# A graph network's elementwise operations over all nodes: 8 of 25 tiles given from VectorE to GpSimd

**Trace summary.** The page is one execution under the profiler, slowest core; times in us unless marked ns, Lnnn a source line. Parts: engine busy times, 40 slices in busy tenths (PEclk is TensorE's granted clock), DMA queues, the critical chain, the costliest instruction groups (busy, mean ns, idle before and its releaser), DMA issues. The chain is left out here.

```text
span 4958.1 us, 72083 instructions
## 1 busy us (share of the span) xinstructions
PE 1993.8 (40%) x10841; PEld 1637.2 (33%) x10841; DVE 3388.9 (68%) x12441; ACT 1327.6 (27%) x3455; POOL 2762.2 (56%) x2864
## 2 busy tenths in 40 slices
PE   1000000000034444334444344443597686896883
PEld 1000000000024444223333233332376475575673
DVE  6651888888868888666666666666465566565664
ACT  0210111111123333201111011110265364464562
POOL 1465656666147777057776077774175374472672
PEclk9999999999965555555555655555799898897996
DMA  1011333333124444133333033332265463562661
GB/s 39 21 9 32 46 45 45 45 46 44 13 62 94 94 94 94 34 94 105 105 104 93 31 107 105 105 105 58 92 187 131 121 188 88 166 188 60 189 175 39
DMA packets 458116, 432.56 MB, mean 87 GB/s; under 512 B 285203, under 2 KB 362796, under 8 KB 457427
## 3 DMA queue, kind: packets, MB, share of 16 engines
q0 software_dynamic: 117728, 289.15, 24.5%
q1 hardware_dynamic: 340214, 141.76, 11.8%
HBM read 377.66 MB, written 52.93 MB: 87 GB/s over the span
## 5 line engine op out<-in xcount | busy, mean ns | idle before, releaser
L1669 POOL DMA_INDIRECT rows<-table,sources x1344 | 1296.9, 965 | 845.4 <-issue 395.1
L1717 PE MATMUL ps<-pv,ident 128*128 128x136 f32 (+1 forms) x2688 | 717.3, 447 | 1033.3 <-DVE pv L1818 1032.5
L2214 POOL DMA_INDIRECT rows<-table,sources x768 | 735.2, 957 | 697.4 <-DMA sources<-source_ranks 475.0
L1717 PEld LDWEIGHTS ps<-pv,ident 128*128 128x128 f32 x2688 | 612.6, 326 | 1133.6 <-DVE pv L1818 1133.6
L1087 POOL DMA_INDIRECT stage<-table,slot x520 | 501.5, 964 | 328.8 <-DMA slot<-slots 160.7
L903 PE MATMUL ps<-ident,htile 128*128 128x128 f32 x250 | 50.0, 348 | 1372.5 <-ACT htile L878 1362.3
L903 PEld LDWEIGHTS ps<-ident,htile 128*128 128x128 f32 x250 | 38.2, 181 | 1382.4 <-ACT htile L878 1365.0
L1682 ACT ACTIVATE pv<-dif 128x16 f32<-128x16 f32 x336 | 77.9, 232 | 1389.2 <-DVE dif L1806 1380.0
L1784 DVE TENSOR_TENSOR prod<-rows,stage 128x512 f32<-128x512 f32 x224 | 155.1, 692 | 361.0 <-issue 247.1
L2235 PE MATMUL ps<-stage,query_now 128*128 128x400 f32 x768 | 305.1, 524 | 82.7 <-ACT query_now L2328 82.6
L2411 DVE TENSOR_TENSOR prod<-rows,stage 128x512 f32<-128x512 f32 x192 | 132.9, 692 | 185.9 <-issue 148.6
(11 more groups left out here) (484 smaller groups left out, 5603.1 us busy)
## 6 DMA issues: line engine op xcount, KB each, us to landing
x_all<-edge_bias SPq DMA_DIRECT2D x192, 400.0 KB
rows<-table,sources POOLq DMA_INDIRECT x2112, 2.8
edge_bias<-stage SPq DMA_DIRECT2D x28, 800.0 KB
table<-stage SPq DMA_DIRECT2D x150, 128.0 KB
sources<-source_ranks SPq DMA_DIRECT2D x528, 2.0 KB
stage<-table,slot POOLq DMA_INDIRECT x520
slot<-slots SPq DMA_DIRECT2D x336, 4.0 KB, 1.7
slot<-slots SPq DMA_DIRECT2D x192, 2.0 KB
```

Source lines behind the costliest of these rows:

```text
L1669: G.indirect_dma_start(out=rows[:, j, r, 0:table.shape[1]], out_offset=None, in_=table, in_offset=bass.IndirectOffsetOnAxis(ap=sources[:, ...
L1717: mm = nc.tensor.matmul(ps[:, j % 2, 0:W], ident[:, :], pv[:, j, r, 0:W], start=(r == 0), stop=(r == RANKS - 1))
L2214: G.indirect_dma_start(out=rows[:, j, r, 0:table.shape[1]], out_offset=None, in_=table, in_offset=bass.IndirectOffsetOnAxis(ap=sources[:, ...
```

**Old kernel.**

- time, median of 3 runs: 4957.18 us (4956.03 to 4963.12)
- the profiled execution's own time: 4959.89 us
- its span in the profile: 4958.1 us
- VectorE busy: 3388.9 us (68%)
- GpSimd busy: 2762.2 us (56%)
- TensorE matmul busy: 1993.8 us (40%)
- ScalarE busy: 1327.6 us (27%)

**Reference program.**

```python
x = x + _L0_gnn_ref(h, edge_index)                       # h = relu(layernorm(x)) before each
x = x + _L1_gnn_ref(h, ...)                              # GAT: softmax over edges, + bias, + x, layernorm
x = x + _L2_gnn_ref(h, ...)                              # 2 layers, below
x = x + _L3_gnn_ref(h, ...)                              # 4 layers of attention over the edges
# layer 1, after the sums over the edges
out = out.reshape(n, H * C) + bias
y = x + out
# layer 2, after the sums over the edges
out = jax.ops.segment_sum(msg, tgt, num_segments=n).reshape(n, HID)
x_r = h @ Wskip + bskip
beta = jax.nn.sigmoid(jnp.concatenate([out, x_r, out - x_r], axis=-1) @ Wbeta)
h = beta * x_r + (1.0 - beta) * out
h = jax.nn.relu(gamma * (h - mu) * jax.lax.rsqrt(var + EPS) + beta_bn) + h_res   # mu, var over the nodes
```

**Change tried.** A new helper, `shared_block`, runs a list of operations on two engines: VectorE does tiles 0 to 16 of each, GpSimd tiles 17 to 24. Each engine waits for its own operation before the next one; the two meet at the end of the block. The 27 two-input operations over all tiles go there: the sums into `x_all` after layers 1 and 2, three operations after the loop of layer 1, and eleven in each of layer 2's two layers. Reductions, small operations and the last one with `scalar_tensor_tensor` stay in `vector_block`s, so that 13 blocks more are run. The function's core:

```diff
+SHARED_VECTOR_TILES = 17
+        def shared_block(*steps):
+            with nc.Block() as block:
+                @block.vector
+                def _(dve):
+                    for step in steps:
+                        vec_op(step(V, slice(0, SHARED_VECTOR_TILES)))
+
+                @block.gpsimd
+                def _(pool):
+                    for step in steps:
+                        pool_did.need(pool, pool_did.did(step(G, slice(SHARED_VECTOR_TILES, T))))
+
         def add_to_x(what):
-            vector_block(lambda: V.tensor_tensor(x_all[:, :, :], x_all[:, :, :], what, ALU.add))
+            shared_block(lambda e, t: e.tensor_tensor(x_all[:, t, :], x_all[:, t, :], what[:, t, :], ALU.add))
...
-            lambda: V.tensor_tensor(heads_of(ta[:, :, :]), sums[:, :, :, 0:C], spread(qe[:, :, :], 3, C), ALU.mult),
-            lambda: V.tensor_tensor(ta[:, :, :], ta[:, :, :], spread(vec["L1_bias"][:, :], 1, T), ALU.add),
-            lambda: V.tensor_tensor(ta[:, :, :], ta[:, :, :], h_all[:, :, :], ALU.add))
+            lambda: V.reciprocal(qe[:, :, :], qe[:, :, :]))
+        shared_block(
+            lambda e, t: e.tensor_tensor(heads_of(ta[:, t, :]), sums[:, t, :, 0:C], spread(qe[:, t, :], 3, C), ALU.mult),
+            lambda e, t: e.tensor_tensor(ta[:, t, :], ta[:, t, :], spread(vec["L1_bias"][:, :], 1, t.stop - t.start), ALU.add),
+            lambda e, t: e.tensor_tensor(ta[:, t, :], ta[:, t, :], h_all[:, t, :], ALU.add))
...
+            size = lambda t: t.stop - t.start
+            shared_block(
+                lambda e, t: e.tensor_tensor(heads_of(tb[:, t, :]), spread(We.rearrange("p (h c) -> p h c", h=HEADS), 1, size(t)),
+                                             spread(sums[:, t, :, C + 1], 3, C), ALU.mult),
+                lambda e, t: e.tensor_tensor(heads_of(tb[:, t, :]), heads_of(tb[:, t, :]), sums[:, t, :, 0:C], ALU.add),
+                lambda e, t: e.tensor_tensor(heads_of(ta[:, t, :]), heads_of(tb[:, t, :]), spread(qe[:, t, :], 3, C), ALU.mult),
+                lambda e, t: e.tensor_tensor(tb[:, t, :], ta[:, t, :], spread(col[:, 0, :], 1, size(t)), ALU.mult))
+            vector_block(
                 lambda: V.tensor_reduce(gate, tb[:, :, :], X, ALU.add),
                 lambda: V.tensor_tensor(gate, gate, gate2, ALU.add))
...
+            shared_block(
+                lambda e, t: e.tensor_tensor(tb[:, t, :], skip[:, t, :], ta[:, t, :], ALU.subtract),
+                lambda e, t: e.tensor_tensor(tb[:, t, :], tb[:, t, :], spread(gate[:, t], 2, D), ALU.mult),
+                lambda e, t: e.tensor_tensor(tb[:, t, :], tb[:, t, :], ta[:, t, :], ALU.add))
...
+            shared_block(
+                lambda e, t: e.tensor_tensor(ta[:, t, :], tb[:, t, :], spread(col[:, 2, :], 1, size(t)), ALU.subtract),
+                lambda e, t: e.tensor_tensor(tb[:, t, :], ta[:, t, :], ta[:, t, :], ALU.mult))
...
+            shared_block(
+                lambda e, t: e.tensor_tensor(ta[:, t, :], ta[:, t, :], spread(col[:, 3, :], 1, size(t)), ALU.mult),
+                lambda e, t: e.tensor_tensor(ta[:, t, :], ta[:, t, :], spread(v_gate[:, l, 4 * D:5 * D], 1, size(t)), ALU.add))
+            vector_block(
                 lambda: V.scalar_tensor_tensor(out=h_all[:, :, :], in0=ta[:, :, :], scalar=0.0, in1=h_all[:, :, :],
                                                op0=ALU.max, op1=ALU.add))
```

More of the change, by code:

```diff
@@ L1940, in program @@
             lambda: V.tensor_scalar(qe[:, :, :], sums[:, :, :, C], 1e-16, None, ALU.add),
-            lambda: V.reciprocal(qe[:, :, :], qe[:, :, :]),
-            lambda: V.tensor_tensor(heads_of(ta[:, :, :]), sums[:, :, :, 0:C], spread(qe[:, :, :], 3, C), ALU.mult),
-            lambda: V.tensor_tensor(ta[:, :, :], ta[:, :, :], spread(vec["L1_bias"][:, :], 1, T), ALU.add),
-            lambda: V.tensor_tensor(ta[:, :, :], ta[:, :, :], h_all[:, :, :], ALU.add))
+            lambda: V.reciprocal(qe[:, :, :], qe[:, :, :]))
[3 more added lines that the diff above has]
+            lambda e, t: e.tensor_tensor(ta[:, t, :], ta[:, t, :], h_all[:, t, :], ALU.add))
         layer_norm(h_all[:, :, :], ta[:, :, :], gamma=vec["L1_gamma"][:, :], beta=vec["L1_beta"][:, :])
@@ L1993, in program @@
                 lambda: V.tensor_scalar(gate, gate, 1.0, None, ALU.add),
[L1994 to L1997, removed]
+                lambda: V.reciprocal(gate, gate))
+            shared_block(
+                lambda e, t: e.tensor_tensor(tb[:, t, :], skip[:, t, :], ta[:, t, :], ALU.subtract),
+                lambda e, t: e.tensor_tensor(tb[:, t, :], tb[:, t, :], spread(gate[:, t], 2, D), ALU.mult),
+                lambda e, t: e.tensor_tensor(tb[:, t, :], tb[:, t, :], ta[:, t, :], ALU.add))
             node_sum(tb[:, :, :])
             vector_block(
-                lambda: V.tensor_scalar(col[:, 2, :], ps[:, 0, 0:D], 1.0 / N, None, ALU.mult),
-                lambda: V.tensor_tensor(ta[:, :, :], tb[:, :, :], spread(col[:, 2, :], 1, T), ALU.subtract),
-                lambda: V.tensor_tensor(tb[:, :, :], ta[:, :, :], ta[:, :, :], ALU.mult))
+                lambda: V.tensor_scalar(col[:, 2, :], ps[:, 0, 0:D], 1.0 / N, None, ALU.mult))
+            shared_block(
+                lambda e, t: e.tensor_tensor(ta[:, t, :], tb[:, t, :], spread(col[:, 2, :], 1, size(t)), ALU.subtract),
+                lambda e, t: e.tensor_tensor(tb[:, t, :], ta[:, t, :], ta[:, t, :], ALU.mult))
             node_sum(tb[:, :, :])
@@ L2010, in program @@
                 lambda: V.reciprocal(col[:, 3, :], col[:, 3, :]),
-                lambda: V.tensor_tensor(col[:, 3, :], col[:, 3, :], v_gate[:, l, 3 * D:4 * D], ALU.mult),
-                lambda: V.tensor_tensor(ta[:, :, :], ta[:, :, :], spread(col[:, 3, :], 1, T), ALU.mult),
-                lambda: V.tensor_tensor(ta[:, :, :], ta[:, :, :], spread(v_gate[:, l, 4 * D:5 * D], 1, T), ALU.add),
+                lambda: V.tensor_tensor(col[:, 3, :], col[:, 3, :], v_gate[:, l, 3 * D:4 * D], ALU.mult))
+            shared_block(
+                lambda e, t: e.tensor_tensor(ta[:, t, :], ta[:, t, :], spread(col[:, 3, :], 1, size(t)), ALU.mult),
+                lambda e, t: e.tensor_tensor(ta[:, t, :], ta[:, t, :], spread(v_gate[:, l, 4 * D:5 * D], 1, size(t)), ALU.add))
+            vector_block(
                 lambda: V.scalar_tensor_tensor(out=h_all[:, :, :], in0=ta[:, :, :], scalar=0.0, in1=h_all[:, :, :],
```

**Predicted.** VectorE's serial operations between the loops were taken to bound the changed stretches. Turn-taking (+8 to +44 us) plus 6.5 us of blocks gave +15 to +51; +36 was taken: 4993 us, range 4972 to 5014.

**Effect.** The kernel now needs 0.68% more time.

The changed kernel takes 4992.35 us (median of 4 runs, 4989.89 to 4995.91) against 4956.60 us before: the ratio is 1.0068, with a 95% interval of 1.0052 to 1.0084. It is slower, by 0.7%.

A forecast was written before the change was run, and what follows sets the result against it.

The forecast's parts named there:

- the path that sets the end: Between the loops: VectorE runs one operation after another, nothing overlapping, GpSimd idle; 27 shared operations could give back 29 us.
- The turn-taking: In the shared operations: VectorE and GpSimd each shut the other out while reading; 2.43 us plus GpSimd's hold replaces 3.49.
- The size of the turn: GpSimd's hold on VectorE per shared operation: 1.36 to 2.7 us, so +0.3 to +1.65 us each, +8 to +44 in all.
- the copy's hold: Early in the trace: GpSimd's 392-element copy held VectorE 0.52 us, scaled to 1.36 us for 1024 elements, 2.7 if doubled.
- The blocks: At the boundaries of the 13 added blocks: about half a microsecond each, 6.5 us.
- The total: Whole kernel: +36 us, slightly over the middle of +15 to +51, giving 4993 us.
- The other side: Shared operations: float32 operands interleave, GpSimd finishes 8 tiles within 2.43 us, kernel falls to 4935 us; chance of faster 0.10.

**Why the kernel became slower, and where the prediction held.**

**The main cause.** VectorE's operations with two SBUF inputs and GpSimd's that read SBUF did not overlap. They took turns, a whole operation at a time, so that splitting 25 tiles into 17 and 8 added the engines' times instead of running them side by side. And a turn of GpSimd costs more than it saves: an operation held VectorE up for 0.24 us per tile on GpSimd ((4.36 - 2.42) / 8, with 4.36 us the mean row), where VectorE itself takes 0.13 us for a tile ((3.49 - 2.42) / 8). The 27 shared operations took 117.6 us on VectorE (rows of 4.0 to 4.6 us) where all 25 tiles by VectorE alone had taken 94.3 us: 23.3 of the 35.75 us by which the kernel became slower. With GpSimd only writing the same 8 tiles, VectorE's operations took 2.42 us and the kernel 4932.55 us, against 4957.76 us before (median of 18 executions); with VectorE's second operand in PSUM they took 2.42 us beside the same GpSimd operations and the kernel 4941.34 us. So it needs both sides: two SBUF inputs on VectorE and reads on GpSimd. GpSimd was not too slow for its share: with VectorE's operand in PSUM it did its 8 tiles in 1.9 to 2.36 us, less than VectorE's 2.42 for 17. The 13 more blocks account for about 7 us of the loss (below).

**That the work lies on the path that sets the end** was the prediction's first step, and it held: the three stretches that hold these operations grew from 200.3 to 229.8 us, and the span by 33.4 us. In the other direction it shows too: the two runs in which the engines did overlap were faster than before in spite of the 13 extra blocks (ratios 0.9951 and 0.9970).

**The turn-taking was read from one place of the trace of before**, where a GpSimd copy of 1.09 us took 4.47 us behind a two-input operation of VectorE on bfloat16. That carried over to float32 operations on both sides. The Trainium skill (SBUF — State Buffer, Who interferes with whom) says that a VectorE operation with two SBUF inputs and a GpSimd one that reads SBUF contend for ports that are an exclusive lock, and that a GpSimd operation which only writes does not contend. The trace agrees with the first: of an operation that both engines began together GpSimd's part ended after 2.34 us, and VectorE's 2.28 us after that. The run with GpSimd's fills agrees with the second by its 2.42 us.

**The size of the turn was the weak term.** The prediction scaled the copy's hold of 0.52 us for 392 elements to between 1.36 us (one input) and 2.7 us (two inputs) and went for a little above the middle; its 36 us less 6.5 for the blocks leave 29.5 us for the 27 operations. Measured were 23.3 us, 0.86 us for each, which is a mean hold of 1.94 us. Where an operation came first in its block, up to 4.60 - 2.42 = 2.18 us went to GpSimd. Further on in a block, where one of GpSimd's operands was broadcast along the features, or both were the same tile, it held VectorE up for less, and the rows were 4.0 instead of 4.45 us. So neither scaling was right, the term was 6 us too high, and a copy with one input gave only bounds.

**The blocks** were put at half a microsecond each, 6.5 us for 13. The gaps in the three stretches grew by 6.1 us, and the kernel with the blocks alone took 7.8 us more (4965.59 against 4957.76).

**The total** was forecast at +36 us and came out at +35.75 us by the medians. The changed stretches in the profiles give only 29.5 us (23.4 of longer rows and 6.1 of gaps). That the sum was met more closely than its terms is luck: the 6 us by which the turns were put too high were made up by time that the prediction did not reckon with. In the profiled executions 3.9 us of it lie outside the changed stretches, in loops whose code is the same; the other 2.4 us are the profiled pair's smaller difference (33.4 us) against that of the medians. Some loops were a little shorter; layer 3 was 6.5 us longer, from the store of `x_all` to the end: 1465.5 us after, 1459.0 before, and 1458.3 to 1462.6 us in the four other kernels with the same code there. TensorE was busy there for 1106.5 us with the same matmuls, against 1093.2 us before, at a mean granted clock of 0.88 against 0.89 of full speed; but with GpSimd's fills it was busy for 1102.1 us at 0.88 in the shortest of these lengths, so that alone does not explain it. What sets the length in an execution stays open.

**The other side**, that float32 operations would interleave and the time fall to 4935 us, did not come about. It is near what was measured where the engines did overlap: 4932.55 us with GpSimd only writing, and 4941.34 us, one fill of PSUM included, with VectorE's second operand there.

**What to carry to other kernels.**

Before giving part of an elementwise operation to GpSimd, count the SBUF inputs on both sides: with two on VectorE and reads on GpSimd the times add up, and both splits lost (each of the 27 operations 0.40 us with 4 of 25 tiles on GpSimd, and 0.86 us with 8). A smaller share only loses less: each tile given away cost some 0.1 us an operation. The engines ran side by side where one of them stayed out of it, with VectorE's second operand in PSUM or GpSimd only writing. Both of those runs leave out the results of the shared operations on one side or the other, so they show the overlap, and not yet a kernel that is faster by it. In a profile such waiting looks like work: the rows get longer, with no idle time and no releaser in front of them, so compare the mean of a row with the same shape undisturbed.

**What the runs showed of the hardware beyond that.**

- GpSimd's two-input operation on 128x1024 float32 took 2.35 us beside VectorE with its second operand in PSUM, but 1.90 us when one operand was broadcast along the features or both operands were the same tile. VectorE would need an estimated 1.23 us for it, by 1.04 ns an element and 0.16 us in front, from its 3.49 us for 3200 elements and 2.16 us for 1920. The Trainium skill (GPSIMD Engine Reference, Performance versus the Vector engine) gives 1.96 times VectorE's time for 2048 elements; with two full operands 2.35 to 1.23 us is 1.91 times, so the runs agree; for the two cheaper forms it is 1.5 times.
- VectorE's operation with its second operand in PSUM took 2.42 us, as much as with both in SBUF (2.42 us beside GpSimd's fills).
- GpSimd's fill of 128x1024 float32 took 0.95 us.
